# Layer 2's weights prepared during the experts, normalisation moved to GpSimd

### Which function is being tuned?

```python
# x: (4, 256, 256); 16 query heads, 4 key heads, head size 128
x = LN(x + L0_attn(x))      # rotary, causal, softmax(q k * 0.25)
x = LN(x + L0_xattn(x, ctx, ctx))        # 32 heads of 8
x = LN(x + L0_ffn(x))       # 32 experts, 6 of them weighted per token, and a shared one
x = LN(x + L1_attn(x))      # q, k: LayerNorm over the head, rotary; causal; times sigmoid(gate)
x = LN(x + (1-g)*x + g*A)   # A = (S + S.T)/2, S = sigmoid(sim) where among a row's 76 largest
x = LN(x + L1_ffn(x))       # W2 @ hadamard(silu(W1 x) * (W3 x)), hidden size 1024
```

### What was edited?

On the host, the weights of layer 2 are laid out transposed, and the even and odd positions within a query or key head are put in halves. On the chip the preparation stage is left out: GpSimd centres and splits the query, key and value weights one group at a time during the experts, where the graph's thresholded sigmoid and the rotary tables are made too. The experts' last chunks run one half of the tokens after the other; two batches are normalised at the end of that stage and two at the start of the attention. The graph's transposes are put among the first heads. The scores come out negated, so that a minimum gives the bias of the exponential; the scaling of the probabilities by the reciprocal sums moves from VectorE to GpSimd, which now goes through the heads in step. In layer 2 squares are taken of the whole tile and summed by VectorE, and every other sum of the rotation is GpSimd's for the first batch. The dense part's weights are no longer turned; its butterflies are cut in pieces.

```diff
-                    dve.tensor_reduce(mx[:, n % 4, 0:1], ps[:, 0:P], AX, ALU.max)
-                    v = vown.up(dve.tensor_reduce(mx[:, n % 4, 1:2], ps[:, P:3 * P], AX, ALU.max))
-                    dve.wait_ge(vown.sem, v)
-                    dve.tensor_scalar(nmx[:, n % 4, :], mx[:, n % 4, :], -scale, None, ALU.mult).then_inc(max_ready, 1)
-
-                def normalise(n):
-                    dve.wait_ge(exp_done, n + 1)
-                    v = vown.up(dve.reciprocal(rinv[:, n % 4, :], rsum[:, n % 4, :]))
-                    dve.wait_ge(vown.sem, v)
-                    for i, (c0, c1) in enumerate(((0, P), (P, 3 * P))):
-                        m = dve.tensor_scalar(prob[:, n % 3, c0:c1], prob[:, n % 3, c0:c1], rinv[:, n % 4, i:i + 1],
-                                              None, ALU.mult)
-                    m.then_inc(prob_ready, 1)
+                    dve.tensor_reduce(nmx[:, n % 4, 0:1], ps[:, 0:P], AX, ALU.min)
+                    dve.tensor_reduce(nmx[:, n % 4, 1:2], ps[:, P:3 * P], AX, ALU.min).then_inc(max_ready, 1)
+
+                def inverse(n):
+                    dve.wait_ge(exp_done, n + 1)
+                    dve.reciprocal(rinv[:, n % 4, :], rsum[:, n % 4, :]).then_inc(rinv_ready, 1)
...
+                def normalise(n):
+                    pool.wait_ge(rinv_ready, n + 1)
+                    for i, (c0, c1) in enumerate(((0, P), (P, 3 * P))):
+                        m = pool.tensor_scalar(prob[:, n % 3, c0:c1], prob[:, n % 3, c0:c1], rinv[:, n % 4, i:i + 1],
+                                               1.0, ALU.mult, ALU.mult)
+                    m.then_inc(prob_ready, 1)
...
+                for n in range(NH + 8):
+                    if 1 <= n < NH + 1:
+                        normalise(n - 1)
+                    for b, k in steps_at(n):
+                        rope(b, k)
+                    if gated:
+                        dense.pool(pool, n - LAST, projected)
...
+                def split_group(z):
+                    x = head_columns(z)
+                    h, l = cm.w1_hi[:, z, :, :], cm.w1_lo[:, :, W1_COLUMN[W1_GROUPS[z]]:W1_COLUMN[W1_GROUPS[z]] + 512]
+                    pool.wait_ge(w1_loaded, 4 * 16)
+                    if z < len(W1_GROUPS) - 1:
+                        pool.wait_ge(means_ready, z + 1)
+                        heads = x.rearrange("p k (s d) -> p k s d", s=4)
+                        v = pown.up(pool.tensor_tensor(heads, heads, means[:, z].unsqueeze(3).broadcast_to([P, KC, 4, HD]),
+                                                       ALU.subtract))
+                        pool.wait_ge(pown.sem, v)
+                    v = pown.up(pool.tensor_copy(h, x))
+                    pool.wait_ge(pown.sem, v)
+                    pool.tensor_tensor(l, x, h.bitcast(F32), ALU.subtract)
...
+                dve.wait_ge(lo_ready, NGRP)
+                for b in range(2):
+                    dve.wait_ge(un.y_turned, b + 1)
+                    ln.sums(dve, b, bank[4 + b][:, :].rearrange("p (i c) -> p i c", i=TPB), X, vown, None, None)
+                for b in range(2):
+                    ln.scale(dve, b, X)
...
+                def graph(b):
+                    u = use["graph", b]
+                    wait_free(pe, u)
+                    for i in range(TPB):
+                        for j in range(TPB):
+                            m = pe.transpose(b_proj[u % 2][:, i * T + j * P:i * T + (j + 1) * P],
+                                             w.sig[:, TPB * b + j, i * P:(i + 1) * P], ident[:, :])
+                    m.then_inc(projected, 1)
...
-            w1, keep1 = prepare_layer1(nc, cm, A, wA, sim, kth, w1_loaded, early, gam, early_loaded)
+            keep1 = ExitStack()
+            assert next_address(nc) == raw_at
+            w1 = layer1_weights(nc, cm, A, keep1)
```

More of the change, by code:

```diff
@@ L29 @@
 QK_EPS = 1e-6
-MASKED = -1e30
+MASKED = 1e30
 class Count:
@@ L131, in attention_stage @@
         uses += [("project", b, k) for b, k in steps_at(n) if k < NU]
+        uses += [("graph", b) for b in graph_at(n)]
         uses += [("gate", m) for m in gates_at(n)]
@@ L170, in attention_stage @@
             rstd = sb("rstd", [P, 2, 4])
+            ln_moe = LayerNorm(lambda n, s, dt=F32: sb("m" + n, s, dt), lambda n: sem("m" + n), ln.r, first=B - 2)
+            moe_read = sem("moe_read")
         cosw, sinw = w.cosw, w.sinw
         if gated:
-            rotb = w.rotb
-        qb = w.qb if gated else sb("qb", [P, 2, 512])
+            rotb, square = w.rotb, cm.early[:, :].rearrange("p (s n) -> p s n", s=2)
+        qb = None if gated else sb("qb", [P, 2, 512])
         x_turned = sem("x_turned")
@@ L245, in turn @@
                         pe.wait_ge(qT_ready, NQ * b)
+                    if gated and b >= B - 2:
+                        pe.wait_ge(ln_moe.x_new, b - (B - 2) + 1)
                     for kc in range(KC):
@@ L362, in _ @@
                         project(b, k)
+                    for b in graph_at(n):
+                        graph(b)
                     for m in gates_at(n)[1:]:
@@ L367, in _ @@
                     if gated and LAST <= n < NH:
-                        dense.tensor(pe, n - LAST, proj_read, w.ffn_loaded, ident)
+                        dense.tensor(pe, n - LAST, proj_read)
             @block.scalar
@@ L388, in project @@
                             if a >= 2:
[L389 to L403, removed]
+                                act.wait_ge(ssum_ready, a - 1)
+                            act.activation(square[:, a % 2, :], b_proj[u % 2][:, :], ACT.Square).then_inc(squared, 1)
                     if gated and 1 <= k <= NQ:
                         a = NQ * b + k - 1
-                        act.wait_ge(squared, a + 1)
+                        act.wait_ge(ssum_ready, a + 1)
+                        if a == 0:
+                            act.wait_ge(eps_ready, 1)
                         if a >= 2:
@@ L462, in _ @@
                         act.sem_inc(proj_read[u % 2], 1)
+                    if gated and k in (3, 5):
+                        ln_moe.rstd(act, (k - 3) // 2)
                 if gated:
@@ L580, in _ @@
                     project(0, k)
+                    if gated and k in (1, 3):
+                        z = (k - 1) // 2
+                        ln_moe.sums(dve, z, bank[z][:, :].rearrange("p (i c) -> p i c", i=TPB), X, vown, moe_read, None)
+                    if gated and k in (5, 7):
+                        ln_moe.scale(dve, (k - 5) // 2, X)
                 for n in range(NH + 8):
@@ L584, in _ @@
                         dve.wait_ge(y_done, HQ * (b + 1))
+                        if gated and b == 0:
+                            dve.wait_ge(ln_moe.x_new, 2)
                         if gated and b:
@@ L650, in _ @@
-                if gated:
-                    dense.butterflies(pool)
+                for k in range(NSTEP):
+                    rope(0, k)
+                    if not gated and k % 2 and k // 2 < len(w.late):
+                        w.low(pool, w.late[k // 2])
+                for n in range(NH + 8):
[3 more added lines that the diff above has]
+                        rope(b, k)
+                    if gated:
+                        dense.pool(pool, n - LAST, projected)
@@ L1241, in _ @@
                         un.down(pe, n - un.DLAG)
-                for b in range(B):
-                    un.turn_back(pe, b, bank[b], ident)
+                    if n == NU:
+                        for b in range(2):
+                            un.turn_back(pe, b, bank[4 + b], ident)
+                for b in range(2, B):
+                    un.turn_back(pe, b, bank[b - 2], ident)
             @block.scalar
@@ L1258, in _ @@
                         un.gate(act, n)
+                    if n == NU:
+                        act.preload_act_table_set("natural_log_exp_and_others")
                     if n >= 1:
                         un.high(act, n - 1)
-                for ht in range(2):
-                    un.keep(act, ht)
+                    if n == TANH:
+                        act.wait_ge(ranks_ready, 1)
+                        act.activation(sig[:, :, :], sim[:, :, :], ACT.Tanh, scale=0.5).then_inc(sig_tanh, 1)
+                        act.wait_ge(early_loaded, N_EARLY * 16)
+                        act.activation(gam[:, 1:2], gam[:, 0:1], ACT.Tanh, scale=0.5).then_inc(gam_tanh, 1)
+                    if n == NU - 1:
+                        un.keep(act, 0)
+                for b in range(2):
+                    ln.rstd(act, b)
+                un.keep(act, 1)
             @block.vector
@@ L1358, in _ @@
                             rank(*item)
+                            if item == ranking[-1]:
+                                dve.wait_ge(vown.sem, max(ranked.values()))
+                                dve.sem_inc(ranks_ready, 1)
+                    if n >= MEANS and (n - MEANS) % 4 == 0 and (n - MEANS) // 4 < len(W1_GROUPS) - 1:
+                        z = (n - MEANS) // 4
```

(132 more changed lines are left out.)

485 lines of the change are left out of this document (174 added, 311 removed).

### What did one profiled run look like?

How to read it: one execution, slowest core, us unless ns; L and a number is a source line. 1 busy time by engine, 2 the same in 40 slices (tenths; PEclk the granted TensorE clock), 3 DMA queues, 4 the chain that set the end, 5 groups by cost and what they waited for, 6 DMA issues and landing times. The chain is left out here.

```text
span 1243.9 us, 17616 instructions
## 1 busy us (share of the span) xinstructions
PE 1105.5 (89%) x5588; PEld 861.4 (69%) x5588; DVE 874.3 (70%) x2029; ACT 614.6 (49%) x1742; POOL 262.1 (21%) x210
## 2 busy tenths in 40 slices
PE   8789999999699987999999968678988988959895
PEld 3568888888455545777777766567867867848684
DVE  2688796864678756788887467688398497496434
ACT  3235455566367662222222266776575575425334
POOL 1432121200201003111221033433052052060000
PEclk9999999999799997999999989889999999979998
DMA  6000000000400007311100010000000003000001
GB/s 225 1 1 1 1 2 1 1 1 2 115 1 1 1 1 200 101 39 38 39 1 1 1 68 1 1 0 2 1 2 1 1 1 102 3 1 1 1 1 34
DMA packets 38675, 30.90 MB, mean 25 GB/s; under 512 B 19604, under 2 KB 36437, under 8 KB 38327
## 3 DMA queue, kind: packets, MB, share of 16 engines
q1 hardware_dynamic: 38584, 29.77, 8.3%
HBM read 28.72 MB, written 1.05 MB: 24 GB/s over the span
## 5 line engine op out<-in xcount | busy, mean ns | idle before, releaser
L445 ACT ACTIVATE L_prob<-bank,L_nmx 128x128 f32<-128x128 f32 (+1 forms) x256 | 104.9, 417 | 85.7 <-DVE L_nmx L567 85.2
L337 PE MATMUL bank<-wA,L_outT 128*128 128x256 f32 x512 | 134.4, 387 | 0.8 <-DVEq L1892 0.8
L1004 ACT ACTIVATE M_silu<-bank 128x512 f32<-128x512 f32 x52 | 31.1, 597 | 151.2 <-PE bank L969 151.1
L265 PE MATMUL bank<-w_hi,L_xh 128*128 128x512 f32 x192 | 87.2, 454 | 13.1 <-DVE L_xl L507 11.9
L337 PEld LDWEIGHTS bank<-wA,L_outT 128*128 128x128 f32 x512 | 90.8, 195 | 9.1 <-issue 0.9
L564 DVE TENSOR_REDUCE L_mx<-bank 128x1 f32<-128x128 f32 x128 | 37.1, 290 | 84.4 <-PE bank L305 73.4
L314 PE MATMUL bank<-ident,L_prob 128*128 128x128 f32 x384 | 66.2, 283 | 33.2 <-DVE L_prob L574 32.9
L863 DVE TENSOR_REDUCE X_mx<-bank 128x2 f32<-128x512 f32 x128 | 80.3, 683 | 19.5 <-PE bank L793 19.5
L574 DVE TENSOR_SCALAR L_prob<-L_prob,L_rinv 128x128 f32<-128x128 f32 (+1 forms) x256 | 89.2, 391 | 4.6
L482 ACT ACTIVATE L_probT<-bank 128x384 f32<-128x384 f32 x128 | 62.4, 488 | 57.5 <-PE bank L314 55.3
L646 POOL TENSOR_TENSOR L_q_rot<-L_t_cos,L_t_sin 128x512 f32<-128x512 f32 x40 | 51.0, 1275 | 183.3 <-DVEq L545 183.3
(11 more groups left out here) (314 smaller groups left out, 2950.9 us busy)
## 6 DMA issues: line engine op xcount, KB each, us to landing
wA<-in_L_attn_w_qkv SPq DMA_DIRECT2D x4, 1280.0 KB, 13.8
raw_g<-in_L_ffn_wg SPq DMA_DIRECT2D x16, 192.0 KB, 3.8
raw_u<-in_L_ffn_wu SPq DMA_DIRECT2D x16, 192.0 KB, 4.1
raw_d<-in_L_ffn_wd SPq DMA_DIRECT2D x8, 384.0 KB, 4.9
wA<-in_L_ffn_W SPq DMA_DIRECT2D x3, 1024.0 KB, 8.2
wA<-in_L_attn_Wq SPq DMA_DIRECT2D x4, 512.0 KB, 7.3
wA<-in_L_attn_Wo SPq DMA_DIRECT2D x1, 2048.0 KB, 14.4
P_wo_raw<-in_L_attn_w_o SPq DMA_DIRECT2D x1, 2048.0 KB, 7.9
```

The costliest lines, as they stand in the source:

```text
L265: m = pe.matmul(b_proj[u % 2][:, :], x[:, kc, i * P:(i + 1) * P], ww, start=(kc == 0 and z == 0), stop=(kc == KC - 1 and z == 2))
L337: m = pe.matmul(b_y[:, i * C:(i + 1) * C], outT[:, n % 2, i * P:(i + 1) * P], w.wo[:, h, :], start=(h == 0 and i == 0), stop=(h == HQ - 1) ...
L445: m = act.activation(prob[:, n % 3, c0:c1], b_score[n % 2][:, c0:c1], ACT.Exp, bias=nmx[:, n % 4, i:i + 1], scale=scale, accum_out=rsum[:, ...
```

### How long did it take before?

| what | value |
|---|---|
| median of three runs | 1243.12 us (1242.92 to 1245.15) |
| span of the profiled execution | 1243.9 us |
| TensorE (PE) busy | 1105.5 us, 89% |
| VectorE (DVE) busy | 874.3 us, 70% |
| ScalarE (ACT) busy | 614.6 us, 49% |
| GpSimd (POOL) busy | 262.1 us, 21% |
| moved by DMA | 30.90 MB, mean 25 GB/s |

### What was expected?

TensorE was taken to bound the kernel wherever it has work. The terms summed as 34.8 - 3 - 2.6 + 8 + 6 = 43 us less, giving 1200 us, range 1184 to 1215.

### Did it help?

Run time went down by 4.2%.

The changed kernel took 1191.59 us (1190.18 to 1192.26), the kernel before 1243.02 us on the same runs (1241.47 to 1245.15): ratio 0.9582, 95% interval 0.9569 to 0.9596. The changed kernel's profile: TensorE 1071.6 us busy, VectorE 730.3, ScalarE 544.4, GpSimd 451.0.

A forecast was written before the change was run, and what follows sets the result against it.

The forecast's parts named there:

- the preparation stage: Before layer 2's attention: its 34.8 us go, its splitting moved to GpSimd during the experts and counted as free.
- about 3 stay: LayerNorm of the first two batches, at the experts' end and the attention's start, stays on the path: about 3 us.
- a fifth of TensorE's 32.9 us of waiting for probabilities: Nearly all in layer 2's attention: a fifth of these waits saved by lighter VectorE work, -6 us.
- the dense weights' 48 transposes: Over the last heads of layer 2's attention: they go, costing between 7 and 11 us, counted as -8.
- 2.6 us for the graph's: The graph's 16 transposes move into the attention at about 0.16 us each pipelined: +2.6 us.
- The scaling's move: Two VectorE scalings of 0.39 us a head become GpSimd's, off the queue behind LayerNorm and rotation; within the -6 us.
- The feared slowdown: GpSimd's in-order work delays probabilities, TensorE losing 0.5 us in each of 128 heads: 64 us, 1264 us; chance of slower 0.03.
- the two heads of slack before the transposes: Two heads of slack before the probabilities are transposed, named as speaking against the 64 us loss; no size of its own.

### Why was the prediction right, and where its sum was wrong?

**Main cause.** The kernel went from 1243.0 to 1191.6 us, ratio 0.958, and the larger half is that the preparation stage between the experts and layer 2's attention is gone. From the experts' start to the attention's first transposes it takes 251.8 us instead of 280.8: 29.0 of the 55.9 us between the two profiled spans. The other half, 26.3 us, came in that attention: by putting parts back, it comes from the rotation's new path and from VectorE's operations that no longer stand still behind GpSimd's. The first half is read from the two traces; no run put the stage back.

**The stage was on the path, and what is left of its work is hidden.** Forecast: 34.8 us go, about 3 stay, net 31.8. From the experts' start to the attention 29.0 us went; the attention's start, which the forecast counted here, takes 1.9 us longer, so 27.1. GpSimd is busy 96.9 us over the experts instead of 52.2 and TensorE 239.1 instead of 239.4, so the splitting adds nothing to TensorE's work. From the experts' last products to the next stage there are 7.0 us instead of 38.4; the experts up to those products became 2.4 us longer. Not all of the stage was hidden: the products that turned the weights, 152 on TensorE and 21.9 us of its busy time there, are gone, since the host lays the weights out turned, and the metric does not hold the host's time; the graph's transposes went into the attention. How the 29 us divide between what was hidden and what left the chip, no run shows.

**The heads gave 28.2 us, where the sum had 11.4.** The forecast took a fifth of TensorE's 32.9 us of waiting for probabilities as saved, 6 us, and 8 us for the dense weights' 48 transposes, and charged 2.6 us for the graph's. Heads 0 to 48 gave 13.5 us and the last heads 14.7. The 6 us were near: over layer 2's heads these waits fell from 32.0 to 23.2 us, by 8.8. Two other things were missing: that VectorE stands still, told here, and the rotation, told below. The scaling's move was priced by a mean of 0.39 us and as a queue that gets shorter. In the kernel before, VectorE's plain scalings stood still while a GpSimd instruction ran: two scalings that take 0.55 us elsewhere lasted 4.41 us and ended 0.15 us after GpSimd's operation.

- With the plain scaling put back on VectorE the changed kernel took 1197.7 us. With the same scaling there in the form that also writes a sum it took 1189.5 us: the same place in the queue, one instruction more, 8.3 us less. The longest scaling was 1395 ns in the one and 478 ns in the other. So the gain is that VectorE no longer stands still; GpSimd itself is not the better place.
- With a plain operation on two columns back as well, median 0.17 us, it took 1204.5 us: 6.8 us for 128 tiny instructions ahead of an exponential, 43 of them held up, the longest for 1.08 us. What the 0.17 us of each cost by themselves was not separated.
- With GpSimd's operations of 1024 and 2048 columns on the dense weights merely cut into pieces of 512, the kernel before took 1238.5 us instead of 1244.7.

The Trainium skill, page "SBUF — State Buffer", section "Who interferes with whom", has this as an exclusive lock on a port pair that VectorE and GpSimd share: a `tensor_scalar` can take it in its two-port modes, but not in the form that writes its accumulator, and the later one blocks for the whole instruction. By that rule, 478 against 1395 ns is what should be seen, and the trace agrees. The same section has an operation with two SBUF inputs contend with a GpSimd instruction that reads SBUF, and one with at most one SBUF input, outside the two-port modes, not; the rotation's product agrees, whose longest instance is 1780 ns with both inputs in SBUF and 683 ns with one in PSUM.

**The rotation's path was missing from the sum.** The forecast gave no term to what changed in the rotation: one square of the whole tile in place of a copy and four squares with sums, products that read PSUM, and sums moved to GpSimd. With the old path put back the changed kernel took 1212.5 us, 20 us more, all in the heads with projections (280.3 against 260.1 us). With it, 41 of VectorE's 120 products and sums were held up by GpSimd, 36.1 us in all over their medians; in the changed kernel none of the products was. How much of the 20 us is this, how much ScalarE's extra passes, and how much the sums left to VectorE was not separated. Over heads 16 to 48, old rotation and GpSimd scaling together took 182.5 us, the kernel before 181.5, the changed kernel 170.0: in these heads the scaling's move seems to pay only together with the new rotation. The old rotation with the scaling on VectorE was not run in the changed kernel.

**The transposes were no saving in the changed kernel.** The forecast counted 8 us for the dense weights' 48 transposes. Put back on TensorE, without the copies behind them, they left the time at 1192.8 against 1192.7 us: TensorE was waiting there anyway. Over the last heads its granted clock rose from 0.89 to 1.00, its busy time fell from 61.3 to 52.3 us; put back, the transposes add some 4.5 us to that. Whether they cost time at the clock and with the waits of the kernel before, no run shows. The graph's transposes, forecast at 2.6 us, were not measured by themselves.

**So the total fell into the range in part by luck:** 43 us were forecast and 51.4 came. The sum had some 5 us too much for the stage and 8 for transposes that gave nothing when put back; it had nothing for the rotation, 20 us when its old path is put back, and 6 for VectorE's two operations, 12 when both are put back. These effects overlap and cannot be added up; together the heads gave 28.2 us.

**The feared slowdown** was that GpSimd, in order, delays each head's scaling by 0.5 us, 64 us in all. The delay is there, but far smaller: over layer 2's heads TensorE waits 23.2 us for GpSimd's scaling, where it waits 17.9 us with the plain scaling and 13.2 us with the summing one back on VectorE, and waited 32.0 us in the kernel before. With the old rotation the waits for GpSimd's scaling are 37.5 us. That the two heads of slack before the transposes keep them small is argued and not tested.

### What carries over to other kernels?

Look at the longest instance of a cheap VectorE instruction and not only at its mean. Where the long ones all end just behind a GpSimd instruction, VectorE stood still; a form that does not (a product that reads PSUM, or a scaling that also writes a sum) can be worth as much as moving the work: 1189.5 us here with the scaling left on VectorE, 1191.6 with it on GpSimd. Price work where the engine waits: 48 transposes added to the changed kernel cost nothing where TensorE was idle. A stage whose work can go to the host, or to another stage's idle engine, is worth most of its length: 27.1 of 34.8 us here.

### What was not expected of the hardware?

Scaling 128 and 256 columns on VectorE in the form that also sums took 411 ns in the median and 83 ns for the sum's readout, against 345 ns in the plain form, and made the kernel 8.3 us faster: 49 of the plain scalings were held up to the end of a GpSimd instruction, up to 1395 ns, and none in the summing form, whose longest was 478 ns. An operation on two columns, 0.17 us, could last 1.74 us, so size is no protection from this wait.
